# Gate products moved into their own chunk's first half, a shorter front, and a second tree add by DMA

## The diff under test

The order of the weight tiles is new: the gate tiles ("g") of a chunk run in steps 0 to 5 of its own first half for the pairs 2 to 7 of 128-channel tiles, and those of pairs 0 and 1 in steps 6 and 7 of the half before; feed-forward tiles ("f") are dealt out 20 to the first half and 44 to the second, and in the last chunk 32 and 32. The front makes two pairs of gate tiles and of dt tiles instead of four, and the other six dt pairs of chunk 0 go through the ordinary `dt_tile` in steps 0 to 5. ScalarE empties the banks at five points of a step, in the order of the tiles. The second level of the tree becomes an accumulating DMA (`add_halves`), issued when both first-level adds of the unit have landed. The squares of the layer norm are spread over the last step, and scans wait for `carry_set`.

```diff
-PRE_J = 4
+PRE_J = 2
+def ffn_tiles(h):
+    if h // 2 == NCH - 1:
+        return [4] * NI
+    return [2] * 6 + [4] * 2 if h % 2 == 0 else [6] * 6 + [4] * 2
+
 def step_tiles(h, i):
...
+    f0 = sum(ffn_tiles(h)[:i]) + half * sum(ffn_tiles(h - 1))
+    f = [("f", f0 + n) for n in range(ffn_tiles(h)[i])]
+    x, g = [("x", k) for k in range(2)], [("g", k) for k in range(2)]
+    out = [("out", k) for k in range(2)] if h > 0 else []
     if c == NCH - 1:
-        tiles = ffn
-    else:
-        tiles = ffn[:2] + ins + ffn[2:] if s == 0 else ins + ffn
-    if h == 0 and i < PRE_J:
-        tiles = tiles[:4] + [("late", 0)] + tiles[4:] + [("late", 1)]
-    return tiles + ([("out", 0), ("out", 1)] if h > 0 else [])
+        return f[:3] + g + f[3:] + out if half == 0 and i < 6 else f + out
+    if half == 0:
+        if i == 0:
+            return g + x + f + out
+        return x + f[:1] + g + f[1:] + out if i < 6 else x + f + out
+    if i < 6:
+        n = {0: 4, 3: 2}.get(i, 3)
+        return f[:n] + out + f[n:]
+    return g + f + out
+def evictions(h, i):
+    points = {1: [], 2: [], 3: [], 4: []}
+    n = 0
+    for kind, k in step_tiles(h, i):
+        if (kind, k) == ("out", 0):
+            continue
+        point = [1, 2, 2, 3, 3, 4, 4, 4][n]
...
+def leaving(h, i, point):
+    if point > 0:
+        return evictions(h, i)[point]
+    return evictions(*step_before(h, i))[4] if (h, i) != (0, 0) else []
 def dt_job(h, i):
     c = h // 2
+    if h == 0 and i < NI - PRE_J:
+        return 0, PRE_J + i
...
+def gate_job(h, i):
+    c = h // 2
+    if h % 2 == 0 and i < 6:
+        return c, i + 2
+    if c < NCH - 1 and h % 2 == 1 and i >= 6:
+        return c + 1, i - 6
...
-                    carry_in(U0, 0)
                     decays(U0, 0)
+                    carry_in(U0, 0)
...
                     decays(U0, 1)
-                    if s in (1, 2):
-                        hidden_gelu(h, i - 1)
-                    if prev[0] >= 0 and prev[1] % 4 >= 2:
-                        partial_sum(*prev, 3)
-                    if prev[0] > 0:
-                        out_tile(*prev)
...
+                    evict(h, i, 0)
                     carry_in(U0, 1)
...
                     decays(U0, 2)
                     decays(U0, 3)
+                    evict(h, i, 1)
...
+                    decays(U1, 0)
                     carry_in(U1, 0)
                     decays(U1, 1)
+                    evict(h, i, 2)
...
                     carry_in(U1, 1)
                     decays(U1, 2)
                     decays(U1, 3)
...
+                    evict(h, i, 3)
...
             def drives(U, j):
                 wait(dve, paired[j], 16 * U)
+                if j == 1:
+                    wait(dve, halved, 16 * (U - 1))
...
             def scan(U, j, b):
+                if b == 0:
+                    dve.wait_ge(carry_set, 2 * U + j + 1)
...
             def finish(U, on_chip=False):
-                dve.wait_ge(paired[0], 16 * (U + 1))
...
                 else:
-                    dve.wait_ge(paired[1], 16 * (U + 1))
-                dve.tensor_tensor(work[:, a, :, 0:TS], work[:, a, :, 0:TS], work[:, b, :, 0:TS], ALU.add).then_inc(folded, 1)
-                dve.wait_ge(folded, U * 2 + 1)
+                    dve.wait_ge(halved, 16 * (U + 1))
                 dve.tensor_tensor(work[:, a, 0:2, 0:TS], work[:, a, 0:2, 0:TS], work[:, a, 2:4, 0:TS], ALU.add).then_inc(folded, 1)
...
+            def add_halves(U):
+                for j in range(2):
+                    pool.wait_ge(paired[j], 16 * (U + 1))
+                pool.dma_start(work[:, held(U, 0)[0]].rearrange("p n t -> p (n t)"), work[:, held(U, 1)[0]].rearrange("p n t -> p (n t)"),
+                               accum_op=ALU.add).then_inc(halved, 16)
...
+                    store_staged(h, i, 0)
+                    if U0 > 0:
+                        add_halves(U0 - 1)
                     add_pair(U0, 0)
                     if combine_job(h, i):
                         load_gx(*combine_job(h, i))
+                    store_staged(h, i, 1)
                     add_pair(U0, 1)
                     if dt_job(h, i):
                         store_dt(*dt_job(h, i), 0)
+                    store_staged(h, i, 2)
+                    add_halves(U0)
                     add_pair(U1, 0)
+                    store_staged(h, i, 3)
                     if U1 < NH * DT - 1:
                         add_pair(U1, 1)
```

More of the change, by code:

```diff
@@ L51, with step_before @@
 NPAR = C_EPS + 2
+def ffn_tiles(h):
+    if h // 2 == NCH - 1:
+        return [4] * NI
+    return [2] * 6 + [4] * 2 if h % 2 == 0 else [6] * 6 + [4] * 2
 def step_tiles(h, i):
-    c, half, s = h // 2, h % 2, i % 4
-    ins, ffn = [("in", k) for k in range(2)], [("ffn", k) for k in range(4)]
-    if c == NCH - 1:
-        tiles = ffn
-    else:
-        tiles = ffn[:2] + ins + ffn[2:] if s == 0 else ins + ffn
-    if h == 0 and i < PRE_J:
-        tiles = tiles[:4] + [("late", 0)] + tiles[4:] + [("late", 1)]
-    return tiles + ([("out", 0), ("out", 1)] if h > 0 else [])
+    c, half = h // 2, h % 2
+    f0 = sum(ffn_tiles(h)[:i]) + half * sum(ffn_tiles(h - 1))
+    f = [("f", f0 + n) for n in range(ffn_tiles(h)[i])]
+    x, g = [("x", k) for k in range(2)], [("g", k) for k in range(2)]
+    out = [("out", k) for k in range(2)] if h > 0 else []
+    if c == NCH - 1:
+        return f[:3] + g + f[3:] + out if half == 0 and i < 6 else f + out
[14 more added lines that the diff above has]
+        point = [1, 2, 2, 3, 3, 4, 4, 4][n]
+        if h // 2 < NCH - 1:
+            if h % 2 == 1 and i == 3 and n == 1:
+                point = 1
+            if h % 2 == 0 and i == 0 and n == 3:
+                point = 2
+        points[point].append((h, i, kind, k))
+        n += 1
+    return points
+def step_before(h, i):
+    return (h, i - 1) if i > 0 else (h - 1, NI - 1)
+def leaving(h, i, point):
+    if point > 0:
+        return evictions(h, i)[point]
+    return evictions(*step_before(h, i))[4] if (h, i) != (0, 0) else []
 W_NO, M_NO = {}, {}
@@ L76 @@
             W_NO[h_, i_, kind_, k_] = len(W_NO)
-            if kind_ in ("in", "ffn"):
+            if kind_ != "out":
                 M_NO[h_, i_, kind_, k_] = len(M_NO)
@@ L81 @@
         W_NO["last", j_, m_] = len(W_NO)
+F_KEY = {(key_[0] // 2, key_[3]): key_ for key_ in M_NO if key_[2:3] == ("f",)}
 G_NO = {}
@@ L87 @@
     for i_ in range(NI):
[L88 to L96, removed]
+        for point_ in range(4):
+            for key_ in leaving(h_, i_, point_):
+                if (key_[2] == "f" and key_[3] % 16 >= 8) or (key_[2] == "out" and key_[0] < NH - 1):
+                    G_NO[key_] = len(G_NO)
+assert not any(evictions(NH - 1, NI - 1)[4])
 def ssm_job(h, i):
@@ L242, in pair_states, with u_use, ut_gate_use, gx_gate_use @@
             return slice(j * 2 * Q, (j + 1) * 2 * Q)
[L244 to L263, removed]
+        def u_use(e, j):
+            return j if e == 0 else NI + (e - 1) * (NI + 2) + j
+        def ut_gate_use(e, j):
+            return NI + (e - 1) * (NI + 2) + NI + j
+        def gx_gate_use(e, j):
+            return j if e == 0 else NI + (e - 1) * (NI - 2) + j - 2
         def staged_before(h):
@@ L341, in _ @@
                     for n, (kind, k) in enumerate(tiles):
[L342 to L346, removed]
+                        if kind == "x":
+                            src = w_x[2 * i + k]
+                        elif kind == "g":
+                            src = w_g[2 * gate_job(h, i)[1] + k]
+                        elif kind == "f":
+                            src = (w_1 if k % 16 < 8 else w_2)[k // 16 * GRP + k % 8]
+                        else:
+                            src = w_o[2 * i + k]
+                        weight((h, i, kind, k), src)
                         if n == 3:
@@ L354, in _ @@
                     if half == 1 and i == 5:
-                        sp.wait_ge(product_done, done((h, i, "ffn", 3)))
+                        sp.wait_ge(product_done, max(done((h, i, kind, k)) for kind, k in step_tiles(h, i) if kind == "f"))
                         if c + 2 < NCH:
@@ L395, in mean_sum, with square_sum @@
                 mm.then_inc(mean_full, 1)
-            def square_sum(e, out, scratch):
+            def square_sum(e, out, scratch, ks=range(HT)):
                 if e >= 2:
                     pe.wait_ge(centered, HT * (e + 1))
-                for k in range(HT):
+                for k in ks:
                     pe.wait_ge(sq_full, HT * e + k + 1)
@@ L451, in _ @@
                     ssm_products(0, j - 1)
+            square_sum(1, p_st[1][:, :], [dtb[:, 0], dtb[:, 1]])
             ssm_products(0, NI - 1)
-            square_sum(1, p_st[1][:, :], [dtb[:, 0], dtb[:, 1]])
             ssm_close(0)
+            bank_product(("g", 0), xn[0])
             ssm_square_means(0)
[L456 to L460, removed]
+            bank_product(("g", 1), xn[0])
+            dt_product(0, 0, 0)
```

(157 more changed lines are left out.)

185 lines of the change are left out of this document (42 added, 143 removed).

## The program it belongs to

```python
xn = layernorm(x)                                  # x: 2 x 1024 tokens, 1024 channels
proj = xn @ W_in.T                                 # 2048 channels of x, 2048 of gate
u = silu(conv_b + sum_j conv_w[:, j] * shift(x, j))
ts, Bm, Cm = rms(u @ W_x.T split 64, 16, 16)
dt = softplus(ts @ W_dt.T + b_dt)
state = state * exp(dt * A) + (dt * u) * Bm        # a scan over tokens, 16 states a channel
y = (sum_n state_n * Cm_n + u * D) * silu(gate)
s = y @ W_out.T
g = silu(gelu(xn @ inter_w + inter_b) @ output_w + output_b)
out = x + s * g
```

## Where the time went without the edit

| what | value |
|---|---|
| median of three runs | 3570.76 us (3569.24 to 3572.52) |
| the profiled execution's own time | 3567.71 us |
| its span in the trace | 3565.9 us |
| PE busy | 3334.5 us, 94% |
| DVE busy | 3185.0 us, 89% |
| ACT busy | 1873.6 us, 53% |
| POOL busy | 442.8 us, 12% |
| L823, drive, DVE, 128x2048 | 586.0 us, 256 times, 2289 ns |
| L907 and L904, convolution taps, DVE, 128x512 | 747 ns and 484 ns |
| L946, first of the three operations of a dt tile, DVE, 128x512 | 687 ns |
| software DMA queue (GpSimd's) | 30.4% of 16 engines' span |
| HBM read and written | 389.35 MB and 105.12 MB |

### Profiler output for the unedited kernel

How to read it: one execution, slowest core, us unless ns; L and a number is a source line. 1 busy time by engine, 2 the same in 40 slices (tenths; PEclk the granted TensorE clock), 3 DMA queues, 4 the chain that set the end, 5 groups by cost and what they waited for, 6 DMA issues and landing times. The chain is left out here.

```text
span 3565.9 us, 27890 instructions
## 1 busy us (share of the span) xinstructions
PE 3334.5 (94%) x8600; PEld 1634.9 (46%) x8600; DVE 3185.0 (89%) x2607; ACT 1873.6 (53%) x3635; POOL 442.8 (12%) x580
## 2 busy tenths in 40 slices
PE   8899999899999999999999999999999968787878
PEld 3344444344444455444444445444444534343436
DVE  3259999999969999999986999999999899999995
ACT  2155545476736544457764644547676544444441
POOL 0000101111101010111111101111211111111110
PEclk9999999999999999999999999999999989898989
DMA  3245555767767566687765756586867755676676
GB/s 127 99 159 155 158 157 143 208 176 188 193 169 208 157 179 168 164 229 191 193 192 151 204 162 177 153 226 183 202 174 205 202 151 151 151 208 159 168 181 182
DMA packets 239523, 624.26 MB, mean 175 GB/s; under 512 B 32400, under 2 KB 87696, under 8 KB 235280
## 3 DMA queue, kind: packets, MB, share of 16 engines
q0 software_dynamic: 68608, 212.11, 30.4%
q1 hardware_dynamic: 147152, 341.16, 28.8%
q10 hardware_dynamic: 23616, 69.22, 5.3%
HBM read 389.35 MB, written 105.12 MB: 139 GB/s over the span
## 5 line engine op out<-in xcount | busy, mean ns | idle before, releaser
L379 PE MATMUL pm<-xn,wts 128*128 128x512 f32 x3968 | 1748.6, 599 | 50.2 <-ACT hid L604 20.4
L379 PEld LDWEIGHTS pm<-xn,wts 128*128 128x128 f32 x3968 | 757.5, 192 | 1010.9 <-issue 979.4
L832 DVE TENSOR_TENSOR_SCAN work<-decay,work 128x1028 f32<-128x1028 f32 x512 | 1162.4, 2291 | 15.1 <-ACT decay L548 6.5
L379 PE MATMUL pm<-hid,wts 128*128 128x512 f32 x2048 | 905.5, 601 | 113.8 <-ACT hid L614 113.0
L548 ACT ACTIVATE decay<-unit,aneg 128x256 f32<-128x256 f32 x2048 | 858.4, 496 | 126.4 <-DVE work L832 123.6
L379 PEld LDWEIGHTS pm<-hid,wts 128*128 128x128 f32 x2048 | 392.7, 193 | 616.2 <-issue 498.9
L840 DVE TENSOR_TENSOR work<-work,cbc 128x2048 f32<-128x2048 f32 x256 | 587.0, 2293 | 37.4 <-DMA cbc<-bc_d 10.9
L823 DVE TENSOR_TENSOR work<-bbc,dtu 128x2048 f32<-128x2048 f32 x256 | 586.0, 2289 | 5.5 <-DMA work<-work 1.0
L1041 POOL DMA_DIRECT2D work<-work x255 | 222.7, 873 | 2636.1 <-DVE carry L842 2609.1
L379 PE MATMUL p_out<-yin,wts 128*128 128x256 f32 x1824 | 406.1, 381 | 6.6 <-issue 6.6
L379 PEld LDWEIGHTS p_out<-yin,wts 128*128 128x128 f32 x1824 | 348.3, 191 | 79.0 <-issue 34.0
(11 more groups left out here) (115 smaller groups left out, 1923.3 us busy)
## 6 DMA issues: line engine op xcount, KB each, us to landing
wts<-in_w SPq DMA_DIRECT2D x256, 512.0 KB, 4.5
work<-work POOLq DMA_DIRECT2D x255, 514.0 KB, 5.3
wts<-in_w_o SPq DMA_DIRECT2D x128, 512.0 KB, 3.9
unit<-spill SPq DMA_DIRECT2D x128, 384.0 KB, 4.4
wts<-in_w_x SPq DMA_DIRECT2D x64, 512.0 KB, 4.0
wts<-in_w_g SPq DMA_DIRECT2D x64, 512.0 KB, 4.1
g_d<-stage POOLq DMA_DIRECT2D x128, 256.0 KB, 7.5
spill<-ut ACTq DMA_DIRECT2D x120, 256.0 KB, 4.1
```

Of the source, the lines that this page charges most:

```text
L379: mm = pe.matmul(out, lhsT=wts[:, n % NW, k], rhs=rhs[:, k], start=start and k == 0, stop=stop and k == 7)
L832: dve.tensor_tensor_scan(flat, decay[:, n % 2].rearrange("p n t -> p (n t)"), flat, 0.0, ALU.mult, ALU.add).then_inc(decay_free, 1)
```

## Forecast, written ahead of the run

TensorE was taken to set the pace from 300 to 2800 us and VectorE in the last chunk; 3570 - 25 - 20 - 15 + 30 - 19 gave about 3520 us, between 3465 and 3580.

## Measured

The edit saved 2.2% of the run time.

The changed kernel takes 3490.89 us (3487.77 to 3496.26, 4 runs) against 3571.64 us for the kernel before on the same chip: a ratio of 0.9778, with a 95% interval of 0.9764 to 0.9792, some 80 us less. The profiled execution is the slowest of the four (3496.26 us); its span is 3494.0 us, 71.9 us under that of before, so that parts cut from the traces add up to some 72 us and not to 80.

The account below looks back on a forecast made before the run.

Parts of the forecast that it names:

- The main cause: Last chunk: twelve gate products, 85 us of TensorE, move from the full stretch into its first half.
- The front, 25 us less: Front: four gate products, 28 us, are taken out, so it ends about 25 us earlier.
- The first half chunk, 20 us less: First half chunk: six tiles a step, 44 us, become bound by VectorE at 52 us; 20 us less.
- The last half's 19 us less: Second half of the last chunk: gains 2.4 us a step, 19 us less.
- The five halves between, 15 us less: Next five half chunks: stay on TensorE and shed perhaps 15 us of waits.
- The first half of the last chunk, 30 us more: First half of the last chunk: from about 45 us a step to 49.5 in six steps, 30 us more.
- The rival: DMA adds in series: a 1.5 us stall in two thirds of 128 units gives back 130 us; slower, chance 0.18.
- The margin of 2 us: DMA adds in series take 12.4 us; VectorE wants the result 14.3 us after the unit's last product.

## Review

### Why the prediction was right, and where its sizes were off

It said 3520 us, faster, in 3465 to 3580; 3490.89 us was measured. Its sum takes 49 us off the kernel before, the two traces differ by 72. The kind of gain and its main place were right; most of the five sizes were not, and that the total came out near owes something to luck: 16 us promised too much in the middle stand against 23 too little in the last chunk's first half and 11 in the first half of all. Its parts, against the two traces (a half is half a chunk, eight steps; the last chunk is the seventh and the eighth):

- The main cause was named: products of TensorE now run where TensorE stood idle. The last chunk's twelve gate products, 12 x 7 = 84 us, went into its first half, where TensorE's idle time fell from 63 us to 0 and the half grew by 7 us. The prediction says that they leave the full stretch before it, but that half did not get shorter (401.5 us, then 419.5), since twelve feed-forward products took their place. The room came at the other end: the front and the first half lost 74 us of TensorE's busy time and 57 us of their length. With the second add left on VectorE the kernel took 3523.85 us, where the kernel before took 3567.53, so this and the rest of the new order bring 44 us of the 80; the DMA add brings the other 36. With the twelve products put back into the half before, beside the feed-forward products, the kernel took 3553.5 us, 65 us above the change.
- That step is what the Trainium skill, in "Perfetto Trace Analysis", section Optimization Strategy, says of kernels whose most contended engine changes over time: performance "may be improved by interleaving those regimes". This case agrees: the same 84 us of products cost 90 us in the half full of TensorE work and 27 in the half that VectorE paced.
- The front, 25 us less by four products fewer, came out at 26.5. That the size fits is in part luck: with the old number of tiles in the front the changed kernel took 40 us more, and its first scan began at 280.0 us, where the old kernel, with as many tiles, began at 260.3. The new front is slower for the same work (TensorE waits for gate weights, and step-size tiles are made one at a time), and the fewer tiles made up for that.
- The first half chunk, 20 us less, gave 31. This term was too small: the prediction put all eight steps at 52 us, paced by VectorE, but only six hold step-size tiles; five of these took 50.7 us and the first 48.6, the other two 46.6 and 48.4. Nor do 20 us follow from its 52: eight such steps are 416 us, 12 less than the 427.7 of before.
- The last half's 19 us less gave 14.7 to the last unit's start; the end behind it gave another 8 (79.9 us before, 71.8 after), which the prediction did not have. With the add back on VectorE the end is as short (70.9 us), with the DMA add alone it is not (81.3): it comes with the rest of the change; which part of it was not tested.
- The five halves between, 15 us less by fewer waits of TensorE, gave nothing: they are 0.9 us longer, and TensorE idled 51 us in them before and 53 after. Halves 2 to 5 are 17 us shorter and the sixth is 18 us longer. Other waits fell, but those for gate weights rose from 15.6 to 34.6 us in these halves, a cost of the new order that the prediction did not have.
- The first half of the last chunk, 30 us more by six steps at 49.5 us, cost 7. Behind its first step, of 52.5 us, the steps took 41.8 to 48.7 us; the half lasted as long as TensorE was busy, 373.6 us, at a granted clock of 1.00 where it had been 0.90.
- The rival was that the two DMA adds in series overrun the time at which VectorE wants the sum, at 130 us (which, added to 3520, would be 3650 us and not its 3640). It did not come true where it would cost. VectorE waited for the adds 44 us in all, but only 1.7 us in the first half and 5.6 in the eighth, the two that it paces; 17.4 us lie in the seventh, where TensorE was never idle. The margin of 2 us was nearly used: with 0.9 us to issue and 5.9 to land (5.3 before), two adds in series take some 13.6 us, by an estimate from these figures, of the 14.3. The waits at the next add, in the first, seventh and eighth half (another 0.6 us of the eighth stands at L842):

```profile
DVE work L898 <- DMA work<-work: 1.7, 1, 1.7
DVE work L898 <- DMA work<-work: 17.4, 7, 4.1
DVE work L898 <- DMA work<-work: 5.0, 3, 3.5
```

With the add by DMA alone the old kernel gains 48 us, with the rest of the change alone 44; together 80. So they overlap, by 12 us in these times and by 22 in the traces, and most of it lies in one half that both claim: the add alone saves 21 us in the last chunk's first half, which VectorE then paces, and nothing there once the twelve products stand in it. In the first half of all it is the other way, 9 us alone and 17 beside the new order.

### What to carry to other kernels

Cut the span at the places where the limit changes and count the idle time of the engine with the most work in each part; moving that engine's work into its own idle time was worth about as much as that idle time here (63 us idle; 65 us were lost when the work was put back), and trimming the engine beside it helps only in the parts that this one paces, so that the two overlap where they meet in the same part. Ask what takes the place of the work that moved, and which load now stands in front of the one that is needed. A saving on an engine that runs ahead shows in one half and is given back at the next place where it waits for the other. When work is moved to a chain of DMAs, compare the chain's landing with the time at which the result is wanted, and look again after the change, since the traffic it adds lengthens the landings.

### What the runs showed of the hardware

- TensorE's granted clock came back with the work: 0.90 over the last chunk's first half before (in that chunk TensorE stood still for up to 27.6 us at a time behind ScalarE's hidden tiles), and 1.00 there, all of it at 2.4 GHz, once the gate products filled those gaps. With part of the gaps left it lay between: 0.92 with 52 us of idle time in that half (the DMA add alone), 0.94 with 40 (the twelve products put back). TensorE's 8600 matrix instructions took 9.6 us less in all. Its longest waits from 2779 us on, in the kernel before:

```profile
PE pm L379 <- ACT hid L614: 103.2, 4, 27.6
```

- The extra adds slowed other transfers but not VectorE's own instructions: a unit's load of 384 KB landed in 4.4 us before (the row below), in 5.3 with the DMA add alone, in 4.8 with the rest of the change alone and in 6.0 with both, while the scans stayed at 2291 ns before and after; the software queue took 40.4% of the DMA engines instead of 30.4%. The Trainium skill, "DMA: Bandwidth & Descriptors", section Issuing engines are not separate DMA queues, says that DMAs of SyncE and GpSimd run on the same 16 engines and interleave; the longer unit loads with the DMA add alone agree with that.

```profile
unit<-spill SPq DMA_DIRECT2D x128, 384.0 KB, 4.4
```

- In the kernel before, VectorE's steps of 49.1 us looked like the limit of halves 3 and 5. The DMA add alone made them 46.6 us in the main and cut 15 us from each of these halves, yet 9 and 10 us were given back in the halves behind them: VectorE had run ahead, and there it waited longer for ScalarE's step-size tiles, which rest on TensorE's products. Its waits for them in half 4 and, below, in half 6 (total, times, longest), each time before (1532 to 1980 us, 2378 to 2779 us) and then with the DMA add alone (1511 to 1968 us, 2350 to 2763 us):

```profile
DVE dtb L946 <- ACT dtb L652: 35.6, 2, 31.3
DVE dtb L950 <- ACT dtb L654: 59.2, 7, 32.5
...
DVE dtb L946 <- ACT dtb L652: 6.6, 2, 5.5
DVE dtb L950 <- ACT dtb L654: 31.1, 7, 11.5
```
